# Attention values as rows: probabilities as weights, 17 moving columns

## The chip, the cores and the metric

The kernel runs on the eight cores of one Trainium2 chip. Each core computes two of the sixteen batches and holds a whole copy of the weights; the cores exchange nothing. A time is that of the slowest core on the device, in microseconds; a run's time is a little longer than the span of its instructions in the profile.

## What is computed

A transformer layer on `x` (16 x 128 x 256) with a context `ctx` (16 x 128 x 64): grouped cross-attention with a projection and a residual, then an expert FFN with a residual. The attention has 16 heads of 16 numbers in four groups; the four heads of a group share keys and values, and keys and values are the same 64 columns of the context.

```python
x = x + xattn(layernorm(x), ctx, ctx, Wc, bc)
x = x + ffn(layernorm(x), ...)

# xattn
scores = einsum('bghsd,bgtd->bghst', qh, kh) * scale
probs  = softmax(scores, axis=-1)
out    = einsum('bghst,bgtd->bghsd', probs, vh)
return out.transpose(...).reshape(b, s, 256) @ Wc.T + bc

# ffn, per token
topk_p, topk_idx = top_k(softmax(xt @ w_router), 4)
basis = silu(xt @ w_gate) * (xt @ w_up)            # 8 bases of 128
out   = weighted sum of the bases of four experts @ w_down
out  += silu(xt @ shared_w_gate) * (xt @ shared_w_up) @ shared_w_down
```

## The kernel before

Everything is written by hand, one instruction list per engine, with semaphores between the engines. A list holds calls of small functions such as `values(n, h)`; `n` is the batch of the core (0 or 1), and the order of the calls is the order on that engine. SyncE only starts transfers: the inputs and all weights at the start, each output at the end.

The stages of a batch follow each other, and the two batches are interleaved.

- Layer norm of `x` on VectorE; `q_parts` holds the normalized rows in three rounded parts, `k_parts` the context so too. `transpose_q` and `transpose_k` on TensorE turn them (`bank` is a bank of its accumulators), and ScalarE or VectorE copies the results to `qT` and `kT`. `bridge(count)` issues that many products of constants whose result nobody reads.
- A first pass of products (`max_scores`) gives the scores by row, of which VectorE takes each row's maximum (`maxima`), written into a column of `q_parts`; `transpose_q_max` turns `q_parts` again, now with the maxima, and the copy `q_maxT` (`evacuate_q_max`) feeds the second pass (`scores`), whose result has context rows on the partitions. ScalarE's `exps(n, v)` turns it into `probs[n][v]`, unit `v` being one of four (two halves `h` of the heads, two pairs `p` of groups).
- Values. `v_ones` (one per batch) holds per group 16 columns of values, a column of ones and zeros up to 32, so the sum of the probabilities falls out as a seventeenth result. `values(n, h)` (lines 739 to 756) takes `v_ones` of a group as weights in a strip of 32 columns of the array and `probs` as 256 moving columns; four such products, one per strip, make a block. The result lies with the values on the partitions, so it is copied to `valuesT` (`evacuate_values`, VectorE for batch 0, ScalarE for batch 1) and turned by two transposes (`transpose_values`). From the turned rows VectorE takes the reciprocals of the sums and divides (`reciprocal`, `divide`).
- Projection. The divided rows are turned (`transpose_attn`, copy `evacuate_attnT`), multiplied with the centred projection (`wcT_c`, made by `mean_projection`, `center_projection` on GpSimd and `transpose_projection`), and added in the accumulators to the centred input plus bias (`xcb`, from `add_bias` on VectorE; `seed_y` puts it there). `yT` is the result, copied by `y_full` on ScalarE and split into `yT_hi` and `yT_lo` for the FFN.
- FFN. A wide product is three matmuls, `yT_hi` with `w_hi`, `yT_hi` with `w_lo`, `yT_lo` with `w_hi` (line 818). The weights come in five pieces; `weight_hi(i)` rounds a piece, `weight_lo(i)` subtracts the rounded piece. Before, GpSimd rounds piece 0 and ScalarE the others; GpSimd subtracts pieces 0, 1 and 3, VectorE 2 and 4. `residual(n)` on ScalarE keeps the first sum (`x1`); `route(n)` on TensorE writes the router's logits into the bank that `residual(n)` has read. `transpose_chosen` and `mix_experts` give the coefficients of the bases, `basis(n, k)` on VectorE makes the eight bases, and their sum goes through `down_mixed`, beside `down_shared`.

Each engine takes its list in order, so a call that waits holds up all that is behind it. The accumulators of `values` share a bank with `transpose_attn` (first half) and `qT` of half 0 or the projection.

Of the kernel before, what the change touches and what calls it, by code (L numbers as in the profile page):

```python
# [23 lines left out]
F32 = mybir.dt.float32  # L24
F32R = mybir.dt.float32r
ALU = mybir.AluOpType
# [3 lines left out]
P = 128  # L30
# [14 lines left out]
def build(nc, x, ctx_in, wc, bc, w_router, w_gate, w_up, w_down, amplitudes, expert_scale,  # L45
# [20 lines left out]
    with ExitStack() as stack:  # L66
# [66 lines left out]
        valuesT = two("valuesT", [P, HALVES, 2 * S])  # L133
# [78 lines left out]
        score_ps, probs_done, pv_ps = sems("score_ps"), sems("probs_done"), sems("pv_ps")  # L212
        valuesT_done, pv_rows_ps = [sems(f"valuesT_done{h}") for h in range(HALVES)], sems("pv_rows_ps")
# [105 lines left out]
        def _(pool):  # L319
# [37 lines left out]
            def weight_hi(i):  # L357
                pool.wait_ge(w_loaded[i], 16)
                nc.gpsimd.tensor_tensor(piece(w_hi, i), piece(w_all, i), nc.const_aps.tensor(1.0, [P, KC, W], F32),
                                        ALU.mult).then_inc(w_hi_done[i], 1)  # L360

# [41 lines left out]
            rsqrt(0)  # L403
            k_lo(0)
            k_lo(1)
            rsqrt(1)
            copy_values(0)
            q_again(1)
            center_projection()
            weight_hi(0)  # L410
            weight_lo(0)
            copy_values(1)
# [6 lines left out]
            split_shared_lo(0)  # L419
            sum_to_two(0)  # L420
            sum_to_one(0)
            sum_first_half(1)
            sum_to_one(1)
# [3 lines left out]
        def _(act):  # L427
# [82 lines left out]
            def evacuate_values(n, h):  # L510
                act.wait_ge(pv_ps[n], h + 1)
                nc.scalar.activation(valuesT[n][:, h, :], ps_pv[h][:, 0:2 * S], ACT.Copy).then_inc(valuesT_done[h][n], 1)

# [80 lines left out]
            q_again_second(0)  # L594
# [7 lines left out]
            evacuate_q_max(0, 1)  # L602
            evacuate_wcT()
            exps(0, 2)
            exps(0, 3)
            evacuate_q_max(1, 0)
            weight_hi(1)
            exps(1, 0)
            exps(1, 1)
            evacuate_attnT(0, 0)  # L610
            weight_hi(2)
            exps(1, 2)
            exps(1, 3)
            y_full(0)
            evacuate_values(1, 0)
            y_hi(0, 1)
            evacuate_values(1, 1)
            weight_hi(3)
            weight_hi(4)
            evacuate_attnT(1, 0)  # L620
            evacuate_attnT(1, 1)
            residual(0)
            y_full(1)
            copy_logits(0)
            tanh(0, 0)
            residual(1)
            exp_logits(0)
            tanh_shared(0)
            y_hi(1, 1)
            tanh(0, 1)  # L630
            copy_logits(1)
            y_hi(1, 0)
            copy_chosenT(0)
            exp_logits(1)
            evacuate_sT(0)
            split_down_hi()
            tanh(1, 0)
            copy_chosenT(1)
            tanh_shared(1)
            split_shared_hi(0)  # L640
# [7 lines left out]
        def _(pe):  # L648
# [90 lines left out]
            def values(n, h):  # L739

                pe.wait_ge(probs_done[n], 4 * h + 4)
                if h == 0:
                    pe.wait_ge(v_done[n], 1)
                if n == 1:
                    pe.wait_ge(attnT_done[h][0], 1)
                elif h == 0:
                    pe.wait_ge(qT_done[0][1], 2)
                else:
                    pe.wait_ge(wcT_done, 1)
                for p in range(PAIRS):  # L750
                    for a in range(2):
                        g = 2 * p + a
                        t = nc.tensor.matmul(ps_pv[h][VW * g:VW * (g + 1), 0:2 * S], v_ones[n][:, g, :],  # L753
                                             probs[n][2 * h + p][:, 2 * a:2 * a + 2, :].rearrange("t j s -> t (j s)"),
                                             start=True, stop=True)
                t.then_inc(pv_ps[n], 1)

            def transpose_values(n, h):
                pe.wait_ge(valuesT_done[h][n], 1)
                for j in range(2):  # L760
                    t = nc.tensor.transpose(ps_pv[h][:, W // 2 + j * P:W // 2 + (j + 1) * P],
                                            valuesT[n][:, h, j * S:(j + 1) * S], ident_f[:, :])
                t.then_inc(pv_rows_ps[n], 1)
# [143 lines left out]
            transpose_q(0, 1)  # L907
            bridge(2)
            transpose_k(1)
            max_scores(0, 0)  # L910
            max_scores(0, 1)
            bridge(2)
# [4 lines left out]
            max_scores(0, 3)  # L917
            scores(0, 0)
            transpose_q(1, 1)
# [3 lines left out]
            max_scores(1, 1)  # L923
            transpose_projection()
            values(0, 0)
            scores(0, 2)
            max_scores(1, 2)
            scores(0, 3)
            transpose_q_max(1, 0)
            max_scores(1, 3)  # L930
            transpose_values(0, 0)
            values(0, 1)
            scores(1, 0)
            transpose_q_max(1, 1)
            scores(1, 1)
            seed_y(0)
            transpose_values(0, 1)
            transpose_attn(0, 0)
            scores(1, 2)
            transpose_attn(0, 1)  # L940
            scores(1, 3)
            project(0, 0)
            project(0, 1)
            values(1, 0)
            seed_y(1)
            values(1, 1)
            transpose_x1(0)
            transpose_values(1, 0)
            gate(0, 1, 0)
            transpose_values(1, 1)  # L950
            gate(0, 0, 0)
            transpose_attn(1, 0)
            gate(0, 0, 1)
            transpose_attn(1, 1)
            gate(0, 1, 1)
# [3 lines left out]
            up(0, 0, 0)  # L959
            transpose_x1(1)  # L960
            shared_in(0, 0)
            shared_in(0, 1)
            route(1)
            up(0, 1, 0)
            up(0, 0, 1)
            transpose_chosen(0)
            up(0, 1, 1)
            transpose_shared(0)
            mix_experts(0)
            shared_in(1, 0)  # L970
            gate(1, 0, 0)
            gate(1, 0, 1)
            transpose_chosen(1)
            shared_in(1, 1)
            up(1, 0, 0)
            up(1, 0, 1)
            gate(1, 1, 0)
            mix_experts(1)
            transpose_shared(1)
            gate(1, 1, 1)  # L980
            up_quarter(1, 0, 0)
            up_quarter(1, 0, 1)
            up_quarter(1, 1, 0)
            transpose_mixed()
            up_quarter(1, 1, 1)
# [11 lines left out]
        def _(dve):  # L997
            def y_hi(n, c):
                dve.wait_ge(y_done[n], 1)
                nc.vector.tensor_copy(yT_hi[n][:, c, :], yT[n][:, c, :]).then_inc(y_hi_done[c], 1)  # L1000

            def evacuate_values(n, h):
                dve.wait_ge(pv_ps[n], h + 1)
                nc.vector.tensor_copy(valuesT[n][:, h, :], ps_pv[h][:, 0:2 * S]).then_inc(valuesT_done[h][n], 1)
# [5 lines left out]

            def evacuate_qT(n, p):
                dve.wait_ge(qT_ps[n], p + 1)
                nc.vector.tensor_copy(qT[n][:, p, :, :].rearrange("r j s -> r (j s)"), ps_q[p][:, :]
                                      ).then_inc(qT_done[p][n], 2)

            def evacuate_attnT(n, p):
                dve.wait_ge(attnT_ps[n], p + 1)
                nc.vector.tensor_copy(attnT[n][:, p, :], ps_pv[p][:, 0:S]).then_inc(attnT_done[p][n], 1)
# [244 lines left out]
            moments_of(0)  # L1263
            variance(0)
            center(0)
            q_hi(0, 0)
            q_hi(0, 1)
            q_lo_first()
            q_lo(0, 1)
# [128 lines left out]
```

## Time and profile before

| | us |
|---|---|
| three runs, median (lowest to highest) | 47.27 (47.13 to 47.57) |
| the profiled execution | 47.62 |
| span of its instructions, slowest core (all cores) | 45.5 (44.6 to 45.5) |
| busy: TensorE matmuls, weight loads | 40.6, 32.6 |
| busy: VectorE, ScalarE, GpSimd | 35.7, 28.0, 22.5 |

The page and the trace show the slowest core. An engine's busy time counts its instructions from start to end. A TensorE instruction appears in two parts, a weight load (PEld) and a matmul (PE), and a float32 product as two of each; matmuls overlap, so the start of the next one says more than the length of one. A releaser behind `<-` is what ended the wait. "x2" means a group of two records.

### The profile page before, as it was taken

How to read it: one execution, taken by the hardware profiler on the slowest of the kernel's cores; microseconds unless marked ns; L12 is line 12 of the kernel's file. 1: busy time of each engine (PE TensorE's matmuls, PEld its weight loads, DVE VectorE, ACT ScalarE, POOL GpSimd, SP SyncE). 2: the span in 40 equal slices, each digit the busy share in tenths (PEclk: the TensorE clock that was granted, in tenths of full speed). 3: DMA queues.
4: the chain of work that ended last, by engine and by line, in shares of the span. 5: the costliest groups of instructions: out<-in, count | busy, mean ns of one | idle time of the engine just before them, and what ended most of it. 6: DMA issues, size and time to landing. Idle time of an engine off the chain costs nothing.

```text
span 45.5 us, 977 instructions; the slowest of 8 cores (44.6 to 45.5 us)
## 1 busy us (share of the span) xinstructions
PE 40.6 (89%) x280; PEld 32.6 (72%) x280; DVE 35.7 (78%) x136; ACT 28.0 (62%) x66; POOL 22.5 (49%) x30
## 2 busy tenths in 40 slices
PE   3999379999999988899999999999999999999700
PEld 2777179889949464783878998787887788999300
DVE  1959679999999899598489809999989598996210
ACT  3900657899996995997795555996915800842000
POOL 3201350639399999910001999360073799592000
PEclk9999999999999999999999999999999999999998
DMA  0297378898999988620000000000000000000302
GB/s 0 68 132 249 53 186 147 185 182 198 357 387 320 238 202 264 181 80 7 0 0 0 0 0 0 0 14 0 0 0 0 0 0 0 0 0 0 115 28 87
DMA packets 3876, 4.19 MB, mean 92 GB/s; under 512 B 800, under 2 KB 2848, under 8 KB 3872
## 3 DMA queue, kind: packets, MB, share of 16 engines
q1 hardware_dynamic: 3872, 4.14, 34.8%
q8 instruction: 2, 0.03, 0.3%
q14 instruction: 2, 0.02, 0.2%
HBM read 3.88 MB, written 0.26 MB: 91 GB/s over the span
## 4 chain that ended last, share of the span: by engine, by line
PE 74%; DVE 8%; DMA 6%; issue 3%; ACT 1%; POOL 1%; ACTq 0%
PE bank L818 31%; DMA rows<-in_x 6%; PE bank L705 5%; PE bank L734 4%; PE bank L784 4%; PE bank L753 4%; PE bank L692 4%; PE bank L895 3%; DVE xcb L1073 3%; PE bank L719 2%; PE bank L800 2%; PE bank L900 2%; PE bank L663 2%; PE bank L680 1%; DVE q_maxT L1008 1%
## 5 line engine op out<-in xcount | busy, mean ns | idle before, releaser
L818 PE MATMUL bank<-w_hi,yT_hi 128*128 128x512 f32 (+1 forms) x22 | 9.3, 421 | 0.0
L818 PE MATMUL bank<-w_hi,yT_lo 128*128 128x512 f32 (+1 forms) x22 | 8.3, 376 | 0.0
L818 PE MATMUL bank<-w_lo,yT_hi 128*128 128x512 f32 (+1 forms) x22 | 8.2, 375 | 0.0
L364 POOL TENSOR_TENSOR w_lo<-w_all,w_hi 128x1024 fp32r<-128x1024 f32 x3 | 7.1, 2379 | 0.1
L1081 DVE TENSOR_REDUCE q_parts<-bank 128x4 fp32r<-128x512 f32 x8 | 5.2, 682 | 0.3 <-PE bank L705 0.2
L381 POOL TENSOR_TENSOR rstd<-var,neg_half 128x2 f32<-128x2 f32 x2 | 2.3, 1154 | 6.2 <-DVE var L1128 6.2
L565 ACT ACTIVATE tanh_g<-bank,rstd 128x512 f32<-128x512 f32 x4 | 2.7, 684 | 3.8 <-PE bank L818 3.8
L652 PE MATMUL bank<-const-bfloat16-1.0 128*128 128x256 bf16 x22 | 4.2, 378 | 0.8 <-PEq L1385 0.8
L818 PEld LDWEIGHTS bank<-w_hi,yT_lo 128*128 128x128 f32 x22 | 4.1, 188 | 0.8
L818 PEld LDWEIGHTS bank<-w_hi,yT_hi 128*128 128x128 f32 x22 | 4.2, 189 | 0.8
L1192 DVE SCALAR_TENSOR_TENSOR bases<-bank,coeff,gated 128x128 f32<-128x128 f32 x16 | 4.4, 343 | 0.4
L818 PEld LDWEIGHTS bank<-w_lo,yT_hi 128*128 128x128 f32 x22 | 4.2, 190 | 0.4
L652 PEld LDWEIGHTS bank<-const-bfloat16-1.0 128*128 128x128 bf16 x22 | 2.9, 136 | 1.8 <-issue 0.7
L501 ACT ACTIVATE probs<-bank 128x512 f32<-128x512 f32 x7 | 3.9, 597 | 0.5 <-PE bank L734 0.5
L535 ACT ACTIVATE w_hi<-w_all 128x1024 fp32r<-128x1024 f32 x4 | 4.1, 1056 | 0.0
L734 PE MATMUL bank<-q_maxT,kT 128*128 128x256 f32 x16 | 3.7, 314 | 0.2 <-DVE q_maxT L1008 0.2
L705 PE MATMUL bank<-kT,qT 128*128 128x256 f32 x16 | 3.5, 311 | 0.0
L329 POOL TENSOR_TENSOR rstd<-var_eps,neg_half 128x1 f32<-128x1 f32 x2 | 1.2, 580 | 4.5 <-DVE var_eps L1031 4.5
L734 PEld LDWEIGHTS bank<-q_maxT,kT 128*128 128x128 f32 x16 | 2.4, 188 | 1.3 <-DVE q_maxT L1008 0.5
L692 PE MATMUL bank<-ident_r,q_parts 128*128 128x128 f32 x16 | 2.0, 247 | 1.0 <-ACT q_parts L468 1.0
L1178 DVE SCALAR_TENSOR_TENSOR gated<-tanh_g,bank 128x512 f32<-128x512 f32 x4 | 2.7, 678 | 0.1
L370 POOL TENSOR_TENSOR down_lo<-down_sb,down_hi 128x512 fp32r<-128x512 f32 x1 | 1.3, 1287 | 2.9 <-ACT down_hi L539 2.9
(146 smaller groups left out, 103.4 us busy)
## 6 DMA issues: line engine op xcount, KB each, us to landing
w_all<-in_L_ffn_w_gate SPq DMA_DIRECT2D x2, 512.0 KB, 10.1
w_all<-in_L_ffn_w_up SPq DMA_DIRECT2D x2, 512.0 KB, 11.3
rows<-in_x SPq DMA_DIRECT2D x2, 128.0 KB, 3.5
wc_sb<-in_L_xattn_Wc SPq DMA_DIRECT2D x1, 256.0 KB, 4.4
w_all<-in_L_ffn_shared_w_gate SPq DMA_DIRECT2D x1, 256.0 KB, 9.6
w_all<-in_L_ffn_shared_w_up SPq DMA_DIRECT2D x1, 256.0 KB, 9.9
down_sb<-in_L_ffn_shared_w_down SPq DMA_DIRECT2D x1, 256.0 KB, 7.6
out<-out_sb SPq DMA_DIRECT2D x2, 128.0 KB, 1.7
```

The costliest lines, as they stand in the source:

```text
L364: nc.gpsimd.tensor_tensor(piece(w_lo, i), piece(w_all, i), f32(piece(w_hi, i)), ALU.subtract).then_inc(w_lo_done[i], 1)
L501: nc.scalar.activation(probs[n][v][:, :, :].rearrange("t x s -> t (x s)"), ps_score[v % 2][:, :], ACT.Exp, scale=SCORE_SCALE).then_inc(pro ...
L535: nc.scalar.activation(piece(w_hi, i), piece(w_all, i), ACT.Copy).then_inc(w_hi_done[i], 1)
L565: nc.scalar.activation(tanh_g[half][n][:, :], ffn_bank(n, "gate", half)[:, :], ACT.Tanh, scale=rstd2[n][:, 1:2]).then_inc(tanh_done[n], 1)
L652: nc.tensor.matmul(dst[:, 0:W // 2], ones[:, 0:P], ones[:, 0:W // 2], start=True, stop=True)
L692: t = nc.tensor.transpose(ps_q[h][:, (2 * p + j) * S:(2 * p + j + 1) * S].bitcast(F32R), q_block(n, h, p, j), ident_r[:, :])
L705: t = nc.tensor.matmul(ps_max[p][:, 2 * T * j:2 * T * (j + 1)], qT[n][:, h, 2 * p + j, :], kT[:, n, p, :, :].rearrange("r a t -> r (a t)") ...
L734: t = nc.tensor.matmul(ps_score[p][:, 2 * S * a:2 * S * (a + 1)], kT[:, n, p, a, :], q_maxT[n][:, h, 2 * p:2 * p + 2, :].rearrange("r j s ...
L818: t = nc.tensor.matmul(ffn_bank(n, what, half)[:, 0:width], l[n][:, c, :], r[:, c, col:col + width], start=(c == 0 and i == 0), stop=(c == ...
L1081: nc.vector.tensor_reduce(places[:, p, :, :, 3 * DH], ps_max[p][:, :].rearrange("s (j a t) -> s j a t", a=2, t=T), AX.X, ALU.max).then_inc ...
L1178: nc.vector.scalar_tensor_tensor(out=gated[half][n][:, :], in0=tanh_g[half][n][:, :], scalar=1.0, in1=ffn_bank(n, "gate", half)[:, :], op0 ...
L1192: nc.vector.scalar_tensor_tensor(out=bases[n][:, k, :], in0=src, scalar=coeff[n][:, k:k + 1], in1=gated[half][n][:, i * I:(i + 1) * I], op ...
```

## The change

1. `values(n, h)` becomes `values(n, v)`. The operands change sides: `probs` of one head (128 context rows by 128 query rows) is the weight, and the 17 used columns of `v_ones` move. The result has the query rows on the partitions, in the place where the transposes wrote before. There are eight calls with four products each, and two units of a half signal `pv_rows_ps`.
2. `transpose_values`, `evacuate_values` on both engines, the tile `valuesT` and the zeros of `v_ones` go.
3. Steps change engines: `weight_hi(0)` from GpSimd to ScalarE; the copies `evacuate_qT(1, 1)`, `evacuate_attnT(0, 1)`, `y_hi(0, 0)` from VectorE to ScalarE; `evacuate_q_max(1, 0)` from ScalarE to VectorE and `evacuate_q_max(1, 1)` the other way; `sum_to_one(1)` from GpSimd to VectorE; of the two further copies of a part of `q_parts` of batch 1, the half that GpSimd makes and the half that ScalarE makes are exchanged.
4. The lists of TensorE, VectorE, ScalarE and GpSimd are in a new order, and two more products of `bridge` stand in the first part. SyncE's list is the same.

```diff
-        valuesT = two("valuesT", [P, HALVES, 2 * S])
...
-            def values(n, h):
-
-                pe.wait_ge(probs_done[n], 4 * h + 4)
-                if h == 0:
+            def values(n, v):
+
+                h, p = divmod(v, PAIRS)
+                pe.wait_ge(probs_done[n], 2 * v + 2)
+                if v == 0:
                     pe.wait_ge(v_done[n], 1)
                 if n == 1:
                     pe.wait_ge(attnT_done[h][0], 1)
...
-                for p in range(PAIRS):
-                    for a in range(2):
-                        g = 2 * p + a
-                        t = nc.tensor.matmul(ps_pv[h][VW * g:VW * (g + 1), 0:2 * S], v_ones[n][:, g, :],
-                                             probs[n][2 * h + p][:, 2 * a:2 * a + 2, :].rearrange("t j s -> t (j s)"),
-                                             start=True, stop=True)
-                t.then_inc(pv_ps[n], 1)
-
-            def transpose_values(n, h):
-                pe.wait_ge(valuesT_done[h][n], 1)
-                for j in range(2):
-                    t = nc.tensor.transpose(ps_pv[h][:, W // 2 + j * P:W // 2 + (j + 1) * P],
-                                            valuesT[n][:, h, j * S:(j + 1) * S], ident_f[:, :])
-                t.then_inc(pv_rows_ps[n], 1)
+                for a in range(2):
+                    g = 2 * p + a
+                    for j in range(2):
+                        t = nc.tensor.matmul(pv_rows(h)[:, j, g, 0:DH + 1], probs[n][v][:, 2 * a + j, :],
+                                             v_ones[n][:, g, 0:DH + 1], start=True, stop=True)
+                if p == 1:
+                    t.then_inc(pv_rows_ps[n], 1)
...
-                nc.vector.memset(v_ones[n][:, :, DH + 1:VW], 0.0)
...
-            weight_hi(0)
             weight_lo(0)
...
+            weight_hi(0)
+            exps(0, 2)
             evacuate_wcT()
-            exps(0, 2)
             exps(0, 3)
```

TensorE, from the point where both orders have issued the same steps but for the bridges, just behind `max_scores(1, 1)`; before (right of the arrow the moving operand and the weights; digits behind a name are batch and unit):

```order
L671 MATMUL bank7<-ident_f,wc_c 128x128 x4
L753 MATMUL bank1<-probs00,v_ones0 32x256 x2
L753 MATMUL bank1<-probs01,v_ones0 32x256 x2
L734 MATMUL bank5<-q_maxT0,kT 128x256 x2
L705 MATMUL bank3<-kT,qT1 128x256 x2
L734 MATMUL bank6<-q_maxT0,kT 128x256 x2
L719 MATMUL bank0<-ident_r,q_parts1 128x128 x4
L705 MATMUL bank4<-kT,qT1 128x256 x2
L761 MATMUL bank1<-ident_f,valuesT0 128x128 x2
L753 MATMUL bank7<-probs02,v_ones0 32x256 x2
L753 MATMUL bank7<-probs03,v_ones0 32x256 x2
```

The same place in the changed kernel:

```order
L744 MATMUL bank1<-v_ones0,probs00 128x17 x4
L744 MATMUL bank1<-v_ones0,probs01 128x17 x4
L709 MATMUL bank0<-ident_r,q_parts1 128x128 x4
L724 MATMUL bank5<-q_maxT0,kT 128x256 x2
L661 MATMUL bank7<-ident_f,wc_c 128x128 x4
L695 MATMUL bank3<-kT,qT1 128x256 x2
L724 MATMUL bank6<-q_maxT0,kT 128x256 x2
L695 MATMUL bank4<-kT,qT1 128x256 x2
L751 MATMUL bank1<-ident_f,attn0 128x128
L761 MATMUL bank2<-ident_f,xcb0 128x128 x2
L724 MATMUL bank5<-q_maxT1,kT 128x256 x2
L744 MATMUL bank7<-v_ones0,probs02 128x17 x4
```

The first half's values now come ahead of the transposes of the projection, and `transpose_attn(0, 0)` and `seed_y(0)` (the product with `xcb0`) ahead of the scores of batch 1.

VectorE in the attention, before, from the bias's mean (`BN_AGGR`) on:

```order
L1246 BN_AGGR bias_mean<-bias_stats 128x2
L1081 TENSOR_REDUCE q_parts1<-bank3 128x2x2
L1081 TENSOR_REDUCE q_parts1<-bank4 128x2x2
L1073 SCALAR_TENSOR_TENSOR xcb0<-bias_bc,bias_mean,xc0 128x256
L1086 RECIPROCAL den_rec0<-bank1 128x8
L1004 COPY valuesT0<-bank7 128x256
L1091 TENSOR_TENSOR attn0<-bank1,den_rec0 128x2x4x16
L1008 CAST q_maxT1<-bank0 128x512
```

And in the changed kernel:

```order
L1218 BN_AGGR bias_mean<-bias_stats 128x2
L1045 SCALAR_TENSOR_TENSOR xcb0<-bias_bc,bias_mean,xc0 128x256
L1058 RECIPROCAL den_rec0<-bank1 128x8
L1045 SCALAR_TENSOR_TENSOR xcb1<-bias_bc,bias_mean,xc1 128x256
L1063 TENSOR_TENSOR attn0<-bank1,den_rec0 128x2x4x16
L989 CAST q_maxT1<-bank0 128x512
L1053 TENSOR_REDUCE q_parts1<-bank3 128x2x2
L1053 TENSOR_REDUCE q_parts1<-bank4 128x2x2
```

`xcb0` and a copy of `q_maxT1` have moved ahead of the last two maxima (`TENSOR_REDUCE`).

ScalarE at the head of the FFN, before, from the residual of batch 0 (`x10`) to the second half's tanh:

```order
L530 ACTIVATE x10<-bank2,x1_mean0 128x256
L524 ACTIVATE yT1<-bank0 128x256
L549 ACTIVATE logits0<-bank2,rstd20 128x128
L565 ACTIVATE tanh_g00<-bank3,rstd20 128x512
L530 ACTIVATE x11<-bank0,x1_mean1 128x256
L554 ACTIVATE expo0,exp_sum0<-logits0,neg_top0 128x128
L571 ACTIVATE tanh_s0<-bank1,rstd20 128x256
L520 ACTIVATE yT_hi1<-yT1 128x128
L565 ACTIVATE tanh_g10<-bank4,rstd20 128x512
```

And in the changed kernel, up to the residual of batch 1 (`x11`):

```order
L553 ACTIVATE tanh_g00<-bank3,rstd20 128x512
L512 ACTIVATE yT1<-bank0 128x256
L508 ACTIVATE yT_hi1<-yT1 128x128
L537 ACTIVATE logits0<-bank2,rstd20 128x128
L508 ACTIVATE yT_hi1<-yT1 128x128
L523 ACTIVATE w_hi<-w_all 128x2x512
L553 ACTIVATE tanh_g10<-bank4,rstd20 128x512
L542 ACTIVATE expo0,exp_sum0<-logits0,neg_top0 128x128
L518 ACTIVATE x11<-bank0,x1_mean1 128x256
```

The residual of batch 1 now stands behind the rounding of piece 3 (`w_hi`), the second tanh and the exponentials of the router.

## Rows read from the trace of the kernel before

**Rows 1.** The page's first line.

```profile
span 45.5 us, 977 instructions; the slowest of 8 cores (44.6 to 45.5 us)
```

**Rows 2.** The chain that ended last, shares of the span by engine.

```profile
PE 74%; DVE 8%; DMA 6%; issue 3%; ACT 1%; POOL 1%; ACTq 0%
```

**Rows 3.** Stretches: length, busy PE, PEld, DVE, ACT, POOL (instructions), clock, DMA share, GB/s.

```profile
6.00:12.41 6.41, 6.41 (x57) 6.06 (x58) 6.03 (x18) 5.47 (x16) 2.90 (x6) 1.00 0.91 206
12.41:22.14 9.73, 9.21 (x84) 6.17 (x83) 8.32 (x19) 8.04 (x16) 6.98 (x4) 1.00 0.68 200
22.14:42.90 20.76, 20.76 (x123) 17.37 (x121) 16.90 (x73) 11.86 (x31) 10.97 (x11) 1.00 0.02 6
```

**Rows 4.** Timeline, weight loads: start, us to last end, form [idle before <- releaser].

```profile
17.18 0.20 PEld L777 LDWEIGHTS bank<-ident_f,xcb 128*128 128x128 f32 x2 [0.47 <-DVE xcb L1073]
17.59 0.20 PEld L761 LDWEIGHTS bank<-ident_f,valuesT 128*128 128x128 f32 x2 [0.20 <-DVE valuesT L1004]
...
18.39 0.30 PEld L734 LDWEIGHTS bank<-q_maxT,kT 128*128 128x128 f32 x2 [0.46 <-DVE q_maxT L1008]
```

**Rows 5.** The chain in order of time: start, us, what (ends of matmuls count).

```profile
8.34 0.24 PE bank L656 x2
...
12.57 0.44 PE bank L671 x4
...
40.09 0.71 PE bank L895 x6
40.79 0.43 PE bank L900 x2
```

**Rows 6.** Timeline, matmuls around the first block of values.

```profile
12.41 0.60 PE L671 MATMUL bank<-ident_f,wc_c 128*128 128x128 f32 x4
12.93 0.64 PE L753 MATMUL bank<-probs,v_ones 128*32 128x256 f32 x8
13.50 0.50 PE L734 MATMUL bank<-q_maxT,kT 128*128 128x256 f32 x2
```

**Rows 7.** Timeline, weight loads at `mix_experts` of batch 0.

```profile
31.95 0.30 PEld L812 LDWEIGHTS bank<-mix,chosenT 128*128 128x128 f32 x2
32.17 0.19 PEld L818 LDWEIGHTS bank<-w_hi,yT_hi 128*128 128x128 f32 x1
32.28 0.19 PEld L818 LDWEIGHTS bank<-w_lo,yT_hi 128*128 128x128 f32 x1
```

**Rows 8.** Timeline, matmuls at the same place.

```profile
32.05 0.29 PE L812 MATMUL bank<-mix,chosenT 128*128 128x8 f32 x2
```

**Rows 9.** Line 812 by itself: shortest, median, longest in ns, first and last start.

```profile
L812 PE MATMUL bank<-mix,chosenT x4: 170/216/256, 32.1 to 37.3; 128*128 128x8 f32 x4
```

**Rows 10.** Timeline, weight loads of the first transposes.

```profile
5.97 0.39 PEld L692 LDWEIGHTS bank<-ident_r,q_parts 128*128 128x128 f32 x4 [1.26 <-issue]
6.31 0.40 PEld L680 LDWEIGHTS bank<-ident_r,k_parts 128*128 128x128 f32 x4
```

**Rows 11.** Groups by form, VectorE: busy us, mean ns | idle before.

```profile
L1192 DVE SCALAR_TENSOR_TENSOR bases<-bank,coeff,gated 128x128 f32<-128x128 f32 x16 | 4.4, 343 | 0.4
...
L1004 DVE COPY valuesT<-bank 128x256 f32<-128x256 f32 x2 | 0.8, 382 | 0.0
...
L1013 DVE CAST qT<-bank 128x512 fp32r<-128x512 f32 x1 | 0.7, 673 | 0.0
```

**Rows 12.** Groups by form, ScalarE and GpSimd.

```profile
L364 POOL TENSOR_TENSOR w_lo<-w_all,w_hi 128x1024 fp32r<-128x1024 f32 x3 | 7.1, 2379 | 0.1
...
L535 ACT ACTIVATE w_hi<-w_all 128x1024 fp32r<-128x1024 f32 x4 | 4.1, 1056 | 0.0
...
L565 ACT ACTIVATE tanh_g<-bank,rstd 128x512 f32<-128x512 f32 x4 | 2.7, 684 | 3.8 <-PE bank L818 3.8
...
L359 POOL TENSOR_TENSOR w_hi<-w_all,const-float32-1.0 128x1024 fp32r<-128x1024 f32 x1 | 1.9, 1894 | 0.7 <-DMA w_all<-in_L_ffn_w_gate 0.7
```

**Rows 13.** Timeline, weight loads of `route(1)`.

```profile
29.05 0.52 PEld L800 LDWEIGHTS bank<-router_sb,yT 128*128 128x128 f32 x4 [0.20 <-ACT x L530]
```

**Rows 14.** Timeline, weight loads of the first block of values.

```profile
12.93 0.16 PEld L753 LDWEIGHTS bank<-probs,v_ones 128*32 128x32 f32 x8 [0.17 <-issue]
```

More of the change, by code:

```diff
@@ L923, in _ @@
             max_scores(1, 1)
+            values(0, 0)
+            values(0, 1)
+            transpose_q_max(1, 0)
+            scores(0, 2)
             transpose_projection()
-            values(0, 0)
-            scores(0, 2)
             max_scores(1, 2)
             scores(0, 3)
-            transpose_q_max(1, 0)
             max_scores(1, 3)
-            transpose_values(0, 0)
-            values(0, 1)
+            transpose_attn(0, 0)
+            seed_y(0)
             scores(1, 0)
+            values(0, 2)
+            scores(1, 1)
+            values(0, 3)
             transpose_q_max(1, 1)
[L935 to L938, printed above, removed]
+            values(1, 0)
+            transpose_attn(0, 1)
+            project(0, 0)
             scores(1, 2)
-            transpose_attn(0, 1)
+            project(0, 1)
+            seed_y(1)
             scores(1, 3)
[L942 to L945, printed above, removed]
             values(1, 1)
+            values(1, 2)
             transpose_x1(0)
-            transpose_values(1, 0)
-            gate(0, 1, 0)
-            transpose_values(1, 1)
+            values(1, 3)
             gate(0, 0, 0)
             transpose_attn(1, 0)
+            up(0, 0, 0)
+            transpose_attn(1, 1)
             gate(0, 0, 1)
-            transpose_attn(1, 1)
-            gate(0, 1, 1)
             project(1, 0)
@@ L958, in _ @@
             route(0)
-            up(0, 0, 0)
+            gate(0, 1, 0)
+            gate(0, 1, 1)
             transpose_x1(1)
@@ L1312, in _ @@
+            weigh_attn(0)
+            y_lo(0, 0)
+            mean_of_residual(0)
+            stats2_of(0)
+            divide(1, 0)
+            moments2_of(0)
+            y_lo(0, 1)
+            variance2(0)
+            reciprocal(1, 1)
+            divide(1, 1)
+            square_amplitudes()
+            weight_lo(2)
             weigh_attn(1)
-            variance2(0)
+            mean_of_residual(1)
             weight_lo(4)
+            best_logits(0)
+            y_lo(1, 0)
+            half_reciprocal(0)
@@ L1315, in _ @@
+            y_lo(1, 1)
+            negate_top(0)
+            stats2_of(1)
+            keep_four(0)
             add_powers()
-            best_logits(0)
+            mark_four(0)
+            gate(0, 0)
             add_bases_powers()
-            keep_four(0)
-            mean_of_residual(1)
-            half_reciprocal(0)
-            stats2_of(1)
-            negate_top(0)
-            gate(0, 0)
             moments2_of(1)
-            mark_four(0)
+            gate(0, 1)
+            guard_powers()
@@ L1362, in _ @@
             basis(1, 3)
-            gate(1, 1)
             basis(1, 4)
```

171 lines of the change are left out of this document (69 added, 102 removed).

## The prediction

> **What bounds the kernel now.** I read the span first [rows 1], then the chain of work that ended last: TensorE holds 74% of it, VectorE 8% [rows 2]. A share is a mean over stages, so I went on to the busy time by stretch [rows 3]: from 6.00 to 12.41 us and from 22.14 to 42.90 (the FFN) TensorE is busy throughout; only from 12.41 to 22.14, the attention, is it 0.52 us short (9.73 less 9.21). Ahead of 6.00 it waits for the first layer norm, and after 42.90 come the last addition and the store; the change touches neither. Weight loads show waits more finely than matmuls do, since a load that stands idle holds up what follows. In the attention three of their waits name VectorE: 0.47 for `xcb`, 0.20 for `valuesT`, 0.46 for `q_maxT` [rows 4], together 1.13 us. So TensorE's queue is the limit from 6.0 to 42.9 us, what VectorE could give back is about 1.1 us, and work added to TensorE in the attention pushes the whole FFN behind it.
>
> **Removed from TensorE.** Four blocks `values(n, h)`. Ahead of the first stand four transposes that take 0.44 in the chain [rows 5], 0.11 each; they start at 12.41, so their successor could start at 12.85. The scores behind the block start at 13.50 [rows 6]. That is 0.65 us a block with the gaps on both its sides (all four look alike), 2.6 us in all. Further the eight transposes of `valuesT`, of the same size as those four, 0.11 each: 0.88 us. Removed: 3.48 us.
>
> **Added to TensorE.** Eight calls of `values(n, v)` with four products each. Each of these 32 has float32 probabilities, 128 by 128, as weights, and 17 moving columns. The trace has one near relative, `mix_experts`: float32 weights of 128 by 128, and 8 moving columns. Its one product shows as two weight loads [rows 7], so 32 products are 64 loads. The two start from 31.95 on, and the next line's first load at 32.17, its second at 32.28 [rows 7]: 0.11 us from load to load. Its two matmuls stand much closer: 0.29 us from the start of the first to the end of the second [rows 8], and the longer of them alone takes 0.256 [rows 9], so 0.03 apart. Loads, not columns, set the pace: 64 x 0.11 = 7.04 us. The bounds are 0.03 a load if loads could hide (1.9 us), and 0.085 if they went like those of rounded transposes, four from 5.97 to 6.31 [rows 10] (5.4 us). I take 0.11, since that row has the same operands but for the number of columns. Beside a long product a load is hidden; inside a block of 17-column products there is no long one.
>
> The Trainium skill, "TensorE: Matmul & The Clock Gate", section "LDWEIGHTS (loading the stationary operand)", has a load take its columns divided by 1.2 in ns: an estimate of 107 ns here and 6.8 us for 64. The rows' 0.11 agrees. Its page "TensorEngine Tiling (Array Packing)", section "Instruction Overhead", speaks against the change in general: it puts one moving column at the latency of sixty, so that 17 would gain nothing over 60.
>
> **Off TensorE.** VectorE loses two copies of values (0.38 each), one copy of `qT` (0.67) [rows 11] and two small steps, and `add_bias(0)` moves ahead of two maxima. ScalarE loses two copies of values as well, takes over what VectorE lost of `qT`, `attnT` and `yT`, and the first rounding of a weight piece (1.06), for which GpSimd needed 1.89 [rows 12]. What covers that move: the subtraction behind it takes 2.38 on GpSimd [rows 12], so if ScalarE comes to its rounding at 14 us, `w_lo` is there by 17.5, and the first wide product is not due before 22. With that cover gone, each us late would cost one. As `xcb` and `q_maxT` come earlier, `valuesT` is gone, and TensorE, with more in its queue, comes later to each, I count all 1.13 us of waits as recovered; the bounds are 0 and 1.13. The two more `bridge` products ahead of the first scores cost nothing where TensorE would wait for the copies of `qT` and `kT`, and 0.24 where it would not (two take 0.24 in the chain [rows 5]).
>
> **A new wait.** `route(1)` waits for the residual of batch 1, a ScalarE step, and waited 0.20 us for it already [rows 13]. Now the rounding `weight_hi(3)` (1.06) and `tanh(0,1)` (0.68) [rows 12] stand ahead of that step, which before came ahead of `tanh(0,1)` and long after the rounding. Behind `route(1)` in TensorE's queue stand `gate(1,0)` and all that follows. Carrying both queues forward in their new order with the durations of the trace, TensorE is some 0.3 us ahead of the residual there; I take 0.3, with 0 and 1.06 (the rounding in full) as bounds. GpSimd's `w_lo(3)` hangs on the same rounding and has a thin cover too: it ends under 1 us before `up(0,1,0)` wants it.
>
> **The end.** The last sum of two goes from GpSimd to VectorE, between two bases. Sixteen bases took 4.4 us [rows 11], 0.28 each, so two of them and a sum of that size are 0.84 us, beside `down_shared(0)` and `down_mixed(0)`, 0.71 and 0.43 in the chain [rows 5]. Nothing, and up to 0.28 were that cover gone.
>
> **Sum.** +7.04 - 3.48 - 1.13 + 0.3 = +2.73 us. The profiled run took 47.62 us, of which 45.5 are span [rows 1]; it lies 0.35 above the median of 47.27. I expect 50.35 of a run like it, and 50.0 against the median.
>
> **The rivals.**
> Faster loads, 0.085 us: 5.4 - 3.48 - 1.13 + 0.3 = +1.1, 48.4 us. For it: loads of transposes run so. Against: those are rounded operands in transposes.
> The change wins: loads run side by side, as the 32-column ones do (eight in 0.16 us [rows 14]), and a product costs its two short matmuls: 1.9 - 3.48 - 1.13 = -2.7, 44.6 us. It decides from 0.072 us a load, where 64 of them equal 3.48 + 1.13. Against: the 0.11 above. About that price lies no change, 47.3 us.
> Waits that stay: VectorE and the exponentials hold the array up in other places, none of the 1.13 comes back, the bridges are not covered and `route(1)` waits 0.6: 7.04 - 3.48 + 0.24 + 0.6 = +4.4, 51.7 us. For it: ScalarE has more to do between the exponentials. Against: with 3.6 us more in TensorE's queue, the other engines have more time.
> The clock: blocks in which the array mostly loads could let the granted clock fall from 2.4 to 1.2 GHz, and four us of work would then take eight: 54 us. Against: it stands at 1.00 from 6.00 to 42.90 [rows 3], through all waits.
>
> **How the numbers follow.** Main case 0.68 (50.0, by itself 49.3 to 50.8), faster loads 0.09, waits that stay 0.10, clock 0.03, the win 0.06, no change 0.04. From 48.2 to 51.7 the range takes in the first three but for a part of the waits that stay, and leaves out under 2 in 10. Slower by over 1% is 0.68 + 0.09 + 0.10 + 0.03 = 0.90; faster 0.06; within 1%, about what a measurement of this kernel can tell from no change, 0.04.
>
> **What would show it.** Right: the loads of the new line start 0.11 apart inside a block, 0.9 us a call; no wait for `xcb` or `q_maxT` over 0.2 us; the first wide product near 24.8 us (22.14 + 7.04 - 2.6 - 1.13, less 0.66 for the six transposes of values that stood ahead of it); TensorE's last product 2.7 us after 42.9, and a span near 48.2. Wrong: loads well under 0.11 apart; TensorE idle for over 0.5 us in the attention; a wait for `w_lo`; a granted clock under 1.00 before the end.

## The result and the profile after

| | before | after |
|---|---|---|
| median (lowest to highest), six runs each | 47.41 (47.13 to 47.65) | 52.48 (51.83 to 55.88) |
| profiled execution | 47.62 | 52.17 |
| span, slowest core (all cores) | 45.5 (44.6 to 45.5) | 50.4 (47.4 to 50.4) |
| busy: TensorE matmuls, weight loads | 40.6, 32.6 | 46.9, 41.3 |
| busy: VectorE, ScalarE, GpSimd | 35.7, 28.0, 22.5 | 33.8, 29.8, 19.5 |

The ratio is 1.095, with an interval of 1.087 to 1.103: the changed kernel is slower by 5.1 us, where 2.7 were forecast, and the range ended at 51.7. Single cores lose their clock in every run of the changed kernel, also in the two runs on which this ratio rests, so what follows goes by core.

The page of the changed kernel: its first line, the granted clock in 40 slices, and the engines' shares of the chain that ended last.

```profile
span 50.4 us, 1027 instructions; the slowest of 8 cores (47.4 to 50.4 us)
PEclk9999999999999998558995569999999999999999
PE 93%; DVE 1%; issue 0%
```

The chain is now TensorE almost alone, 93% for 74% before [rows 2], as forecast. That the clock stands at half in two places was not forecast. The view of the cores says how far this goes (span, mean granted clock):

```profile
core 0: 48.8 us, clock 0.959
core 1: 47.4 us, clock 1.000
core 2: 50.0 us, clock 0.927
...
core 5: 50.4 us, clock 0.932
```

Span and clock go together. So two cores have to be read: core 1, which kept 1.00 and shows what the forecast was about, and core 5, the slowest.

**Core 1.** Its stretches (columns as in [rows 3]) are the attention in two pieces and the FFN:

```profile
12.30:18.50 6.20, 6.20 (x59) 6.20 (x58) 4.10 (x10) 5.44 (x10) 2.68 (x2) 1.00 0.80 232
18.50:24.04 5.54, 5.54 (x53) 5.54 (x53) 2.02 (x10) 4.29 (x10) 2.12 (x1) 1.00 0.01 1
24.04:44.60 20.56, 20.56 (x120) 17.20 (x119) 17.43 (x70) 11.63 (x30) 9.69 (x10) 1.00 0.02 6
```

TensorE has no idle time left in the attention, where it was 0.52 us short on the slowest core before [rows 3], and weight loads fill the whole of it, 6.20 of 6.20 and 5.54 of 5.54. The pieces of its chain with the new line, L744, are eight calls in six pieces (start, us):

```profile
12.46 1.69 PE bank L744 x16
...
16.54 0.80 PE bank L744 x8
...
17.67 0.80 PE bank L744 x8
...
18.83 0.87 PE bank L744 x8
...
21.44 1.69 PE bank L744 x16
...
23.39 0.80 PE bank L744 x8
```

They add up to 6.65 us. And the timeline of its weight loads, at the first two calls and at `route(1)`:

```profile
12.18 1.87 PEld L744 LDWEIGHTS bank<-v_ones,probs 128*128 128x128 f32 x16
...
31.30 0.64 PEld L784 LDWEIGHTS bank<-router_sb,yT 128*128 128x128 f32 x4
```

One load lasts 0.19, so sixteen in 1.87 start (1.87 - 0.19) / 15 = 0.112 us apart. At `route(1)` no wait stands behind the row, where 0.20 stood before [rows 13].

**Core 5.** Around the places where the clock falls:

```profile
12.40:18.00 5.60, 5.60 (x53) 5.60 (x52) 4.02 (x10) 5.17 (x10) 2.44 (x1) 1.00 0.98 321
18.00:18.50 0.50, 0.50 (x7) 0.50 (x7) 0.00 (x0) 0.20 (x1) 0.22 (x1) 1.00 0.99 313
18.50:19.00 0.50, 0.50 (x7) 0.50 (x7) 0.43 (x2) 0.05 (x1) 0.50 (x1) 1.00 1.07 331
19.00:19.50 0.50, 0.50 (x7) 0.50 (x7) 0.06 (x1) 0.50 (x1) 0.50 (x1) 1.00 0.56 179
19.50:22.10 2.60, 2.60 (x15) 2.60 (x16) 0.00 (x0) 1.42 (x5) 1.13 (x1) 0.54 0.07 23
...
24.80:26.20 1.40, 1.40 (x12) 1.34 (x11) 1.15 (x7) 0.61 (x2) 0.03 (x1) 1.00 0.00 0
26.20:29.00 2.80, 2.80 (x10) 2.09 (x9) 2.13 (x7) 0.95 (x3) 0.67 (x1) 0.56 0.00 0
```

TensorE is busy in full in all of them, also in the seven microseconds ahead of the first fall, and still the clock falls from its upper level (2.4 GHz) to its lower (1.2 GHz): once behind the fifth of the eight calls of `values`, once behind the last. What that costs is seen in the products that come then (pieces of the chain):

```profile
25.83 0.80 PE bank L802 x3
26.80 1.28 PE bank L802 x3
28.29 1.28 PE bank L802 x3
```

A wide product takes 1.28 us, where core 1 shows 0.70 for the same line. In the profiled execution a core at 0.96 has one such stretch (core 0: behind the last values only), a core at 0.93 two (cores 2 and 5). Over the six runs with eight cores each, the median span is 47.3 us for the 11 cores at a clock of 0.99 or more, 48.7 for the 23 at 0.95 to 0.98, and 50.2 for the 11 at 0.92 to 0.95; three are slower yet. A drop costs 1.4 us, and since the slowest of eight cores ends the run, a run pays for at least two: in each of the six the slowest core stands below 0.94. Why one core falls and its neighbour with the same work does not stays open.

### The profile page after: what moved, and what is told of

The parts are those of the page before. It is cut to its first block, busy times and chain, and to the rows that moved or that the text cites. A ratio compares the mean times of both kernels' runs of the same rounds, so it can differ in the third digit from the quotient of the medians.

```text
span 50.4 us, 1027 instructions; the slowest of 8 cores (47.4 to 50.4 us)
## 1 busy us (share of the span) xinstructions
PE 46.9 (93%) x306; PEld 41.3 (82%) x306; DVE 33.8 (67%) x130; ACT 29.8 (59%) x68; POOL 19.5 (39%) x28
## 4 chain that ended last, share of the span: by engine, by line
PE 93%; DVE 1%; issue 0%
PE bank L802 31%; PE bank L744 14%; PE bank L642 10%; PE bank L768 6%; PE bank L724 5%; PE bank L695 4%; PE bank L682 3%; PE bank L709 3%; PE bank L879 3%; PE bank L784 2%; PE bank L884 2%; PE bank L653 2%; PE bank L646 1%; PE bank L751 1%; PE bank L761 1%; PE bank L670 1%
## 5 line engine op out<-in xcount | busy, mean ns | idle before, releaser
L802 PE MATMUL bank<-w_hi,yT_hi 128*128 128x512 f32 (+1 forms) x22 | 9.8, 445 | 0.0
L744 PEld LDWEIGHTS bank<-v_ones,probs 128*128 128x128 f32 x64 | 7.9, 198 | 0.0
L744 PE MATMUL bank<-v_ones,probs 128*128 128x17 f32 x64 | 7.8, 260 | 0.0
L642 PE MATMUL bank<-const-bfloat16-1.0 128*128 128x256 bf16 x22 | 4.8, 416 | 0.8 <-PEq L1352 0.8
L1058 DVE RECIPROCAL den_rec<-bank 128x8 f32<-128x8 f32 x4 | 0.8, 206 | 6.9 <-PE bank L744 6.9
L523 ACT ACTIVATE w_hi<-w_all 128x1024 fp32r<-128x1024 f32 x5 | 5.3, 1056 | 0.0
L375 POOL TENSOR_TENSOR rstd<-var,neg_half 128x2 f32<-128x2 f32 x2 | 1.4, 698 | 6.0 <-DVE var L1100 6.0
L768 PEld LDWEIGHTS bank<-attnT,wcT_c 128*128 128x128 f32 x16 | 3.3, 289 | 0.2
L768 PE MATMUL bank<-attnT,wcT_c 128*128 128x128 f32 x16 | 3.4, 370 | 0.0
L1038 DVE TENSOR_TENSOR w_lo<-w_all,w_hi 128x1024 fp32r<-128x1024 f32 x2 | 2.4, 1222 | 1.2 <-ACT w_hi L523 1.2
```

What stands on the lines that cost most here:

```text
L523: nc.scalar.activation(piece(w_hi, i), piece(w_all, i), ACT.Copy).then_inc(w_hi_done[i], 1)
L642: nc.tensor.matmul(dst[:, 0:W // 2], ones[:, 0:P], ones[:, 0:W // 2], start=True, stop=True)
L744: t = nc.tensor.matmul(pv_rows(h)[:, j, g, 0:DH + 1], probs[n][v][:, 2 * a + j, :], v_ones[n][:, g, 0:DH + 1], start=True, stop=True)
L768: t = nc.tensor.matmul(ps_y[n][:, c * S:(c + 1) * S], wcT_c[:, p, c * P:(c + 1) * P], attnT[n][:, p, :], start=False, stop=(p == 1 and c = ...
L802: t = nc.tensor.matmul(ffn_bank(n, what, half)[:, 0:width], l[n][:, c, :], r[:, c, col:col + width], start=(c == 0 and i == 0), stop=(c == ...
L1038: nc.vector.tensor_tensor(piece(w_lo, i), piece(w_all, i), f32(piece(w_hi, i)), ALU.subtract).then_inc(w_lo_done[i], 1)
```

## The experiments

Two theories stood at the start. One: the fall of the clock comes from the blocks themselves, in which the array loads weights and few columns pass. The other: it comes from what is around them, the new orders or the run. Beside them the price of a load was to be measured by itself.

**More columns for the same loads.** The order, the loads and their number stay; only the moving columns grow, from 17 to 24, 32 and 128.

```diff
-  t = nc.tensor.matmul(pv_rows(h)[:, j, g, 0:DH + 1], probs[n][v][:, 2 * a + j, :],
-                       v_ones[n][:, g, 0:DH + 1], start=True, stop=True)
+  t = nc.tensor.matmul(pv_rows(h)[:, j, g, :], probs[n][v][:, 2 * a + j, :],
+                       v_ones[n][:, g, :], start=True, stop=True)
```

For 24 columns both slices end at `DH + 8`, for 128 they are `pv_rows(h)[:, j, :, :]` and `v_ones[n][:, :, :]`. With 24 and 32 the further columns hold zeros. With 128 they are those of the other groups and overwrite results, so that kernel does not compute the layer and is read for its time only.

> The changed kernel with 32 moving columns per product instead of 17 (the 15 further columns are zeros again). Theory A (a block of values streams so few columns per weight load that the array counts as idle and the granted clock falls): loads still set the pace, so a core at clock 1.00 keeps its span of 47.1 to 47.7 us; with nearly twice the columns fewer cores fall, median 50 to 52 us. Theory B (the clock falls for another reason: the number of weight loads, the new order, or the longer dense stretch): same clocks and same median as the changed kernel, 52.5 us.

> The changed kernel with all 128 columns of the values tile moving in each product, written over the four slots of a head, so the values of three groups in four are overwritten by those of another head and the attention's result is not the reference's. Two matmuls of 128 float32 columns take 0.22 us, as two loads do, so at clock 1.00 the work takes as long as with 17 columns. Theory A: the granted clock stays at 1.00 on nearly all cores, spans 47.2 to 48.2 us, time 49.5 to 50.2 us. Theory B: clocks of 0.93 to 0.97 on most cores as in the changed kernel, 52.5 us.

> The changed kernel with 24 moving columns, between its own 17 and the 32 that kept the clock up. If the drop depends step by step on how much the products stream: some cores below 1.00, fewer than with 17 columns, median 50 to 51.8 us. If it is all or nothing below 32: 52 to 54 us; if anything above 17 will do: 49 to 50 us, 30 of 32 cores at 1.00.

| columns | median us (before beside it) | cores at 0.99 or more | span of these |
|---|---|---|---|
| 17 (two sets of six runs) | 52.48, 53.25 (47.41, 47.63) | 28 of 96 | 47.3, 47.2 |
| 24 | 50.73 (47.54) | 23 of 40 | 47.0 |
| 32 | 49.82 (47.76) | 30 of 32 | 47.0 |
| 128 | 49.36 (47.76) | 32 of 32 | 47.3 |

The kernel does more work and is faster. With 32 columns the ratio to before is 1.030 (1.019 to 1.042), with 128 it is 1.036 (1.028 to 1.044); both intervals lie clear of that of 17 columns. The chain of core 1 with 128 columns shows why more columns cost so little:

```profile
12.33 1.78 PE bank L744 x16
...
16.43 0.89 PE bank L744 x8
```

0.89 us a call for 0.80, with 7.5 times the columns: the loads set most of the pace in both. With the loads, their number and the order kept, the columns alone take the fall away, and step by step. So few columns for many loads is what brings it.

**The changed kernel once more.** It ran again, unaltered, beside a later set.

> The changed kernel once more, unaltered, on the chip of the next kernel, for its clocks and times beside those: 51.8 to 53.9 us, one to three cores of eight at clock 1.00.

Measured: 53.25 us (52.04 to 60.51) with 47.63 before, 17 of 48 cores at 0.99 or more, their span 47.2. The fall is not an accident of the first set.

**The new values in the old orders.** The kernel before, with the new `values`, without copies and transposes, and with nothing else moved.

```diff
-                        t = nc.tensor.matmul(ps_pv[h][VW * g:VW * (g + 1), 0:2 * S], v_ones[n][:, g, :],
...
+                        for j in range(2):
+                            t = nc.tensor.matmul(pv_rows(h)[:, j, g, 0:DH + 1], probs[n][2 * h + p][:, 2 * a + j, :],
+                                                 v_ones[n][:, g, 0:DH + 1], start=True, stop=True)
...
-            transpose_values(0, 0)
...
-            evacuate_values(0, 0)
```

> The kernel before, all its orders kept; only the values are made in the new way (8 products in the place of each old block) and the copies and transposes of values are gone. Theory A: the loads add 7.0 - 3.5 us, of the waits of 1.1 us most come back, so at clock 1.00 a span near 47.5 to 48.5, and the clock falls on most cores as in the changed kernel: 51.5 to 53.5 us. If the new orders make the clock fall (one form of theory B): clock 1.00 on nearly all cores, 49.5 to 50.5 us.

55.65 us (55.56 to 57.42), a ratio of 1.166 (1.154 to 1.178), above both expected ranges, and not one of 40 cores keeps its clock; the mean is 0.909. Its page:

```profile
PEclk9999999999995555589855555999999999999999
```

The half clock stands in longer stretches than in the changed kernel. The new orders thus are not the cause; with the old ones, where all eight products of a half are one call, it is worse. Which part of the order makes it worse was not taken apart.

**The same with 32 columns**, to see the orders without the clock.

```diff
-  v_ones[n][:, g, 0:DH + 1], start=True, stop=True)
+  v_ones[n][:, g, :], start=True, stop=True)
```

> The orders of before with the new values at 32 columns. Theory A: the clock holds on most cores, so against the same orders with 17 columns (55.65 us) some 4 to 6 us come off, and what is left, 49.5 to 51.5 us, is the price of the loads without the new orders; the difference to the changed kernel at 32 columns (49.8) is what the new orders give back, 0.5 to 1.5 us. If the orders of before keep the array waiting so much that the clock falls anyway: 54 to 56 us.

51.40 us (50.15 to 52.78), ratio 1.067 (1.048 to 1.086); 30 of 40 cores keep the clock, and their span is 48.1. With the new orders and 32 columns it is 47.0: the orders are worth 1.1 us. On core 1 of this run TensorE's loads wait 0.36 us for `probs`, 0.46 for `q_maxT` and 0.20 at `route(1)`, together 1.02; in the changed kernel none of these waits stands.

**Half of the loads.** Probabilities and values are rounded to the format (`fp32r`) that the wide products of this kernel use, which takes one load a product in place of two; 32 columns. The attention is then rounded more than in either kernel.

```diff
-        v_ones = two("v_ones", [P, GROUPS, VW])
+        v_ones = two("v_ones", [P, GROUPS, VW], F32R)
-        probs = [[sb(f"probs{n}{v}", [P, 4, S]) for v in range(UNITS)] for n in range(B)]
+        probs = [[sb(f"probs{n}{v}", [P, 4, S], F32R) for v in range(UNITS)] for n in range(B)]
```

> The changed kernel with probabilities and values rounded to the format of the scores' operands, one load per product instead of two, 32 moving columns. The attention is rounded more than in the reference. If a load costs 0.106 us and loads set the pace: 32 loads fewer, 3.4 us off the span of a core at clock 1.00, so 43.7 to 44.5 us. Theory A: blocks half as long, fewer drops of the clock, time 46 to 48 us. If loads were not the price of the values: no more than 0.5 us off, 52 us.

46.12 us (45.94 to 47.01), ratio 0.966 (0.958 to 0.974), and all 32 cores keep the clock. Their span is 43.95, for 47.0 with 32 float32 columns, so 32 loads less are 3.05 us less: 0.095 a load. That is a lower bound for the load itself, as TensorE now waits 0.18 and 0.21 us for `attn`, which it did not before. The chain of core 1:

```profile
12.17 0.80 PE bank L744 x8
...
15.52 0.39 PE bank L744 x4
...
20.29 0.35 PE bank L744 x4
```

**Half of the loads, few columns.** The same with 18 columns (17 and one of zeros).

```diff
-  v_ones[n][:, g, 0:DH + 1], start=True, stop=True)
+  v_ones[n][:, g, 0:DH + 2], start=True, stop=True)
```

> The rounded version in the new orders with 18 moving columns instead of 32. Loads set the pace, so at clock 1.00 the same span of 43.7 to 44.4 us. Theory A: each block of values is half as long as with float32, but streams still less in it (one pass of 18 columns), so some cores fall: 46.1 to 48.5 us, with clocks below 0.97 on some cores. Theory B, number of loads: 32 loads are too few to let the clock fall, 46.1 us as with 32 columns.

46.02 us (45.89 to 46.13) with 47.23 before, ratio 0.978 (0.968 to 0.988); 32 of 32 cores at 0.99 or more, span 43.9. Few columns alone do not take the clock; in blocks of half the length they leave it. This version and the one before it are faster than both kernels, with the attention rounded more.

**Each rounded product twice.** The 18 columns again, but every product issued twice into the same place: as many loads as in the changed kernel, in another format.

```diff
+                        for _ in range(2):
+                            t = nc.tensor.matmul(pv_rows(h)[:, j, g, 0:DH + 2], probs[n][v][:, 2 * a + j, :],
+                                                 v_ones[n][:, g, 0:DH + 2], start=True, stop=True)
```

> The rounded version with 18 moving columns, each product issued twice to the same place, so 64 loads again (the second product only repeats the first). The rounded version with 32 loads had all cores at 1.00 and 46.0 us. If a long stretch of loads with few columns is what lets the clock fall, whatever the format: spans near 47 us at clock 1.00, many cores below, 50.5 to 54 us. If the float32 format is what matters: all cores at 1.00, 49 to 49.6 us. Either way the difference of the spans at 1.00 to the 32 loads, 43.9 us, prices a load: 3.2 to 3.5 us at 0.10 to 0.11.

55.36 us (52.62 to 55.53), 5 of 32 cores at 0.99 or more with a span of 47.0, mean clock 0.944. The median lies above the range expected for this theory. The page of its slowest core:

```profile
PEclk9999999999999999556996559999999999999999
```

The fall is back without a float32 product in the values. So the format is not the cause; the number of loads with few columns, one behind the other, is. The 32 loads more cost 47.0 - 43.9 = 3.1 us where the clock holds, 0.097 each.

**The rounded values in the old orders**, 32 columns.

```diff
-        probs = [[sb(f"probs{n}{v}", [P, 4, S]) for v in range(UNITS)] for n in range(B)]
+        probs = [[sb(f"probs{n}{v}", [P, 4, S], F32R) for v in range(UNITS)] for n in range(B)]
```

> The orders of before with rounded probabilities and values, 32 columns, one load per product. The loads fall from 64 to 32, 3.2 to 3.4 us off the kernel before it: 46 to 48 us. It tells whether the gain of the rounded version (46.1 us) needs the new orders: 46.0 to 46.4 if not, 47 to 48 if so.

(`v_ones` likewise.) 47.03 us (46.48 to 48.55) beside 47.23, ratio 0.997 (0.991 to 1.003): no difference. 72 of 80 cores keep the clock, span 44.6. Here the orders are worth 0.7 us, and the rounded values need them to win.

**Products ahead of the blocks.** Two products of constants, 128 columns each, ahead of every call of `values`, so that columns pass between the blocks.

```diff
+                for _ in range(2):
+                    nc.tensor.matmul(ps_pv[h][:, S:2 * S], ones[:, 0:P], ones[:, 0:S], start=True, stop=True)
```

> The changed kernel, 17 columns, with two products of constants (128 moving columns, result unread) ahead of each of the eight calls of values: columns streamed elsewhere than in the values themselves. Theory A (the clock falls since the array streams too little in this stretch): the 16 fillers cost some 0.06 to 0.11 us each, 1.0 to 1.8 in all, on a core at clock 1.00 (span 48.1 to 49.3), but fewer than half the cores fall below 1.00, so the median is below the changed kernel's 52.5: 50.5 to 51.5 us. Theory B (it is the narrow products or the number of loads, whatever else runs): most cores fall as before, 53 to 54.5 us.

61.28 us (61.12 to 62.29), 1 of 40 cores at 0.99 or more: none of the theories had this. The timeline of core 5 (VectorE, GpSimd, weight loads) shows a second cause:

```profile
12.98 0.48 DVE L1047 SCALAR_TENSOR_TENSOR xcb<-bias_bc,bias_mean,xc 128x256 f32<-128x256 f32 x1
...
14.25 2.63 DVE L1047 SCALAR_TENSOR_TENSOR xcb<-bias_bc,bias_mean,xc 128x256 f32<-128x256 f32 x1
```

```profile
14.23 2.37 POOL L358 TENSOR_TENSOR w_lo<-w_all,w_hi 128x1024 fp32r<-128x1024 f32 x1 [3.01 <-ACT w_hi L523]
```

```profile
17.13 0.14 PEld L753 LDWEIGHTS bank<-ident_f,attn 128*128 128x128 f32 x1 [1.43 <-DVE attn L1065]
```

`add_bias(1)` takes 2.63 us here for the 0.48 of its twin: it starts 0.02 us behind GpSimd's subtraction and ends 0.28 us behind that one's end. `divide`, behind it in VectorE's list, comes late, and TensorE waits 1.43 us. In the changed kernel the same pair stands the other way round, by 0.24 us:

```profile
14.34 0.44 DVE L1045 SCALAR_TENSOR_TENSOR xcb<-bias_bc,bias_mean,xc 128x256 f32<-128x256 f32 x1
```

```profile
14.58 2.44 POOL L358 TENSOR_TENSOR w_lo<-w_all,w_hi 128x1024 fp32r<-128x1024 f32 x1 [3.03 <-ACT w_hi L523]
```

**The same with that cause taken away**: `add_bias(1)` moves ahead of `reciprocal(0, 0)` on VectorE.

```diff
-            reciprocal(0, 0)
             add_bias(1)
+            reciprocal(0, 0)
```

> The kernel with fillers, and add_bias(1) one place earlier on VectorE, ahead of reciprocal(0, 0). With the fillers that step began 0.02 us behind GpSimd's first subtraction of weights, lasted 2.63 us instead of 0.44 and held the array up for 3.6 us. If GpSimd's operation kept VectorE from memory until its end, add_bias(1) now takes 0.44 to 0.5 us, and the stall of the array is gone on every core: 8 us off. What is then left tests the clock. Theory A (columns streamed anywhere keep the clock up): more cores at 1.00 than in the changed kernel, spans of 48.1 to 48.8 on these, median 50.5 to 51.5 us. Theory B (only the narrow products or their loads matter): clocks as in the changed kernel, and 1 us over it, 53 to 54 us. If the stall was not GpSimd's doing: 60 to 62 us.

53.44 us (51.83 to 56.44): 7.8 us less than with the collision, the two additions together take 0.88 us. So the collision was most of that result. TensorE's own waits were only 1.7 us of it (1.43 for `attn` and 0.29 for `q_maxT` on core 5); with the collision the half clock also lasts longer (mean over the cores 0.876, without it 0.973). For the theories of the clock the run is inconclusive: 20 of 48 cores at 0.99 or more, against 28 of 96 without these products, at a span of 48.3. Products ahead of the blocks, 256 columns a call, help little, where 28 and 60 more columns a call inside them (24 and 32 columns) help much. The products ahead also bring two loads a call. Why they help so little stays open.

## Why the prediction was wrong

The direction was right, the time was not: 50.0 forecast, 52.48 measured. The step that failed is the rival of the clock, put at 0.03 and left out of the sum. The sum beside it came out too high: with 128 columns, where all cores keep their clock, the run is 1.6 us behind the kernel before (49.36 and 47.76), not 2.73.

**The clock, the failed step.** The prediction priced it at 0.03, with "Against: it stands at 1.00 from 6.00 to 42.90 [rows 3], through all waits." The row was read rightly and answers another question. Waits were not what took the clock: on core 5 TensorE is busy without a gap from 12.40 to 19.50 us, and behind that the clock falls. What took it was a long stretch of loads with few columns, and the kernel before holds none; `mix_experts`, which gave the price of a load, is one product at a time between wide ones. The trace of before could not speak against the rival, so 0.03 was too low. Its size was off too: it put 4 us at half the clock into the slowest core, on top of 50.0; measured were 1.4 us a drop and usually two drops. 50.0 + 2.8 would have been 52.8, close to 52.48 by luck, as the 50.0 is a microsecond above what the change costs a run without a drop (47.41 + 1.6 = 49.0). Of the prediction's own signs of being wrong one came, a granted clock under 1.00 before the end. The Trainium skill, "TensorE: Matmul & The Clock Gate", section "Why this matters for your kernels", asks for no long idle gaps between bursts of matmuls; here the engine had none and the clock fell, so where its advice is read as sufficient, the measurement decides.

**Added loads**, 64 x 0.11 = 7.04. Their starts stand 0.112 apart as forecast; what counts in the chain is 6.65, 0.104 each, since part of a call's first load runs beside the product ahead of it. Mis-sized by 0.4. A call is 0.80 to 0.87, not 0.9. The other two prices for a load fall: 0.095 to 0.097 a load is what the runs with 32 loads less and 32 more show, above the 0.085 of faster loads and above the 0.072 from which the change would win.

**Removed waits**, -1.13. TensorE has no idle time on core 1 between 12.30 and 24.04; the waits for `xcb` and `q_maxT` are gone. But the 1.13 was read on core 0, the slowest, and most of it belongs to that core alone. There `add_bias(0)` ran into GpSimd's subtraction already in the kernel before, and took 1.40 us:

```profile
15.73 1.40 DVE L1073 SCALAR_TENSOR_TENSOR xcb<-bias_bc,bias_mean,xc 128x256 f32<-128x256 f32 x1
```

```profile
14.46 2.39 POOL L364 TENSOR_TENSOR w_lo<-w_all,w_hi 128x1024 fp32r<-128x1024 f32 x1
```

It ends 0.28 us behind the subtraction, as in the run with the products ahead. On the other seven cores it takes 0.61 to 0.93 us and TensorE does not wait for `xcb`; on six of them only the wait for `q_maxT` is left of the three, 0.37 to 0.40. So the term was worth 1.13 on the slowest core of that execution and 0.4 on most; whether every run of the kernel before has a core so delayed, its one trace does not show. That the old orders with the new values wait 1.02 us too is chance: of the three waits counted here only that for `q_maxT` is among them.

**Removed work**, -3.48. From the first transpose to the last product it is 38.7 us on core 3 of the changed kernel (at 1.00) and 36.1 on core 1 of the kernel before: +2.6. With 6.65 for the loads and 0.4 for the waits, the work removed comes out at 3.7, an estimate from these; by parts it was not measured. The first wide product starts 18.5 us behind the first transpose on core 1 and 18.2 on core 3, where the forecast had 24.8 - 6.0 = 18.8.

**The new wait at `route(1)`**, +0.3. It did not come: no wait stands at its loads. On core 1 it is 20.56 us from the first wide product to the last product; before it was 20.76, of which the two transposes of values that stood in that stretch took 0.22. The FFN is unchanged.

**The end and the bridges**, 0. Against core 0 before (36.9 us from the first transpose to the last product) core 3 is 1.8 and core 1 2.2 longer, where 2.73 less 0.4 (loads) and 0.3 (wait) is 2.0. Core 1 has two early waits, 0.26 and 0.24 us at 8.95 and 9.49, that core 3 has not. No cost of the bridges or of the end shows itself.

**`weight_hi(0)` on ScalarE**, 0. No wait for `w_lo` stands on TensorE in the changed kernel. But the subtraction behind it on GpSimd now starts just behind `add_bias(1)`, and in the run in which the subtraction came first, the collision cost 7.8 us. The prediction looked for the cover of that step on TensorE only and not for what runs beside it on VectorE.

**The sum over the run.** On a core in the middle that keeps its clock the span moved by 2.4 us (44.8 or 44.9 before, 47.2 to 47.3 after). The slowest of eight moved less, from 45.6 to 47.6 (medians of the runs beside and with 128 columns), as the kernel before had its slowest core 0.9 above the middle and this one has it 0.3 above. The run with 128 columns moved by 1.6; the 0.4 that is left lies outside the spans and was not taken apart. So of the 5.1 us some 1.6 are the change's own work and the rest is the clock: 3.5 by the medians, 2.8 by the ratios (1.095 and 1.036).

## What to carry to other kernels

A small product with a full set of weights costs its loads (here 0.10 us each, two for float32), and columns up to 128 are nearly free beside them (0.89 us a call for 0.80), so changing the operands' sides pays only if the new loads cost less than what is removed: 64 loads lost; 32, of rounded operands, won with the new orders and drew with the old. A clock that stands at 1.00 in a trace speaks for the mix of work in that trace; when a change makes a long stretch of loads with few columns, give the fall of the clock a real chance and price it by the slowest of all cores. Read every core's span beside its clock before explaining a difference, since one core at 1.00 shows the change's own cost. Read the waits on every core too before counting them as recovered: the slowest core's may be its own.

## What was not expected of the hardware

More columns made the kernel faster: 17 columns 52.48 and 53.25 us, 32 columns 49.82, 128 columns 49.36.

An operation of VectorE with two operands of the SBUF took 2.63 us instead of 0.48 when it started 0.02 us behind a subtraction of GpSimd, and ended 0.28 us behind it; started 0.24 us ahead of it, it took 0.44. The Trainium skill, "SBUF — State Buffer", section "SBUF: two separate sides", tells of a pair of ports that such an operation and GpSimd's share, and that the first to start holds for its whole instruction. The two traces agree with that, and so does the 1.40 us in the kernel before.
